# Message pass of a graph layer: one wide product and a sum in PSUM in place of three products and two adds, with the coefficients made per chunk in the first attention pass

## The diff under test

In the message pass one VectorE instruction makes all three products of a step in SBUF (1152 elements per partition), one makes all 3 x 96 scalar-times-coefficient values (ScalarE made a third of them), and one adds the first two products; the third product goes to TensorE as a further matmul of 128 columns per row tile into the same PSUM sums. The add to the table moves behind that add. Coefficients are no longer kept in PSUM; they lie in a ring beside the gathered rows, loaded per chunk by SyncE. They are computed per chunk, not per step, in the first attention pass: ScalarE makes 13 small copies and one store per turn of eight steps, VectorE two small instructions, in the first 66 turns. The tables ahead lose the attribute gathers, transposes and evictions; ScalarE takes over the eviction of the edge weights there. Two step records are merged into others.

```diff
 # tables ahead of the first node phase
-                for buf, tab in ((rows_d, "dst_t"), (rows_w, "ew_t"), (rows_a, "attr_t")):
+                for buf, tab in ((rows_d, "dst_t"), (rows_w, "ew_t")):
...
-                    for a in range(9):
-                        dst = ps[r][:, 3, :] if a == 8 else pa[2 * (n % 2) + a // 4][:, a % 4, :]
-                        last = pe.transpose(dst, rows_a[:, q, a * R + r * P:a * R + (r + 1) * P], ident[:, :])
-                    last.then_inc(tr, 1)
+                    pe.transpose(pw[r][:, 0, :], rows_w[:, q, e], ident[:, :]).then_inc(tr, 1)
...
-                    for col, a, w in single:
-                        act.activation(o_co[:, k % 2, :, col], at(a), ACT.Copy, scale=w).then_inc(coz, 1)
+                act.activation(wr[:, here].rearrange("p (n r) -> p n r", r=C)[:, :, r], pw[r][:, 0, :], ACT.Copy).then_inc(ew, 1)
 # first attention pass: ScalarE, once per step ch of turn g
+            def coefficients(g, ch):
+                if ch == 0:
+                    act.wait_ge(S["attr"][g % 2], 16 * (g // 2 + 1))
+                    if g >= 2:
+                        act.wait_ge(S["cst"][g % 2], 16 * (g // 2))
+                    for d, (_, _, (a, w)) in enumerate(double):
+                        act.activation(second[:, d, :], attr[:, g % 2, a, :], ACT.Copy, scale=w).then_inc(S["c2"], 1)
+                for col, a, w in single[2 * ch:2 * ch + 2]:
+                    act.activation(coef[:, g % 2, :, col], attr[:, g % 2, a, :], ACT.Copy, scale=w).then_inc(S["c1"], 1)
+                if ch == NCH - 1:
+                    act.wait_ge(S["c1"], len(single) * (g + 1))
+                    act.wait_ge(S["cd"], len(double) * (g + 1))
+                    act.nop(nofuse=True)
+                    act.dma_start(env["coef_d"][:, g * T:(g + 1) * T, :], coef[:, g % 2, :, :]).then_inc(S["cst"][g % 2], 16)
+                    attributes(g + 2)
 # first attention pass: VectorE, once per turn
+            def two_terms(g):
+                dve.wait_ge(S["c2"], len(double) * (g + 1))
+                for d, (col, (a, w), _) in enumerate(double):
+                    dve.scalar_tensor_tensor(out=coef[:, g % 2, :, col], in0=attr[:, g % 2, a, :], scalar=w, in1=second[:, d, :],
+                                             op0=ALU.mult, op1=ALU.add).then_inc(S["cd"], 1)
 # message pass: SyncE
+            def fetch(sp, t):
+                j = t % RING
+                sp.dma_start(co[:, j * C:(j + 1) * C, :], env["coef_d"][:, t * C:(t + 1) * C, :]).then_inc(cl[t % 4], 16)
 # message pass: ScalarE
-                        act.activation(vals[:, ch % 2, r, 0:D], hv[:, bass.ds(first + r, 1), :], ACT.Copy, scale=co[:, q, s, 12:13])
-                    for k in range(3):
-
-                        act.activation(vals[:, ch % 2, C - 1, D + k * MUL:D + (k + 1) * MUL], hv[:, bass.ds(first + (C - 1), 1), 0:MUL],
-                                       ACT.Copy, scale=co[:, q, s, 9 + k:10 + k])
+                        act.activation(vals[:, ch % 2, r, 0:D], hv[:, bass.ds(first + r, 1), :], ACT.Copy,
+                                       scale=co[:, bass.ds(first + r, 1), 12])
 # message pass: TensorE
                     for r in range(C):
+                        third = prod[:, ch % 2, r, :, 2, :]
+                        if r == C - 1:
+                            pe.matmul(agg[:, ch % 2, D + 96:MW], oh[:, ch % 2, r, :], third, start=False, stop=False)
                         last = pe.matmul(agg[:, ch % 2, 0:MW], oh[:, ch % 2, r, :], vals[:, ch % 2, r, :],
                                          start=(r == 0), stop=(r == C - 1))
+                        if r < C - 1:
+                            pe.matmul(agg[:, ch % 2, D + 96:MW], oh[:, ch % 2, r, :], third, start=False, stop=False)
 # message pass: VectorE
-                    for i in range(3):
-                        p = prod0[:, ch % 2, :, :, :] if i == 0 else \
-                            prod12[:, 2 * (ch % 2) + i - 1, 0:C * D].rearrange("p (r k u) -> p r k u", r=C, k=4)
-                        dve.tensor_tensor(p, hv[:, here, MUL + i * MUL:MUL + (i + 1) * MUL].unsqueeze(2)
-                                          .to_broadcast((P, C, 4, MUL)),
-                                          cp[:, q, s0:s0 + C, i:12:3].unsqueeze(3).to_broadcast((P, C, 4, MUL)),
-                                          ALU.mult).then_inc(pr, 1)
+                    dve.tensor_tensor(prod[:, ch % 2, :, :, :, :], by_vector, by_coef, ALU.mult).then_inc(pr, 1)
...
-                    dve.tensor_tensor(out, prod0[:, ch % 2, :, :, :].rearrange("p r k u -> p r (k u)"), flat(0), ALU.add).then_inc(p01, 1)
+                    dve.tensor_tensor(out, flat(0), flat(1), ALU.add).then_inc(rd, 1)
                     if before:
                         add_sums(*before, col)
-                    dve.wait_ge(p01, done(m, q, NCH, ch + 1))
-                    dve.tensor_tensor(out, out, flat(1), ALU.add).then_inc(rd, 1)
```

More of the change, by code:

```diff
@@ L76, in ring_groups, with coef_groups @@
     return ceil_div(nt, RING)
+def coef_groups(nt):
+    return ceil_div(nt * C, T)
 def slot_uses(nt, j):
@@ L129, in wigner_112, with build @@
     return r / np.linalg.norm(r)
-def build(nc, x_p, src_p, dst_t, dlast, ew_t, attr_t, weights, out):
+def build(nc, x_p, src_p, dst_t, dlast, ew_t, attr_p, weights, out):
     n_rows = x_p.shape[0]
@@ L137, in build @@
     SP = NBLK * P * C
-    assert NT + NBE <= MASK and n_rows == NBE * P and dst_t.shape[0] == NT + 1 and G >= 6 and NBE >= 4 and NT >= 6 * RING
+    assert NT + NBE <= MASK and n_rows == NBE * P and dst_t.shape[0] == NT + 1 and G >= max(6, coef_groups(NT) + 2) and NBE >= 4 and NT >= 6 * RING
     def scratch(name, shape, dt):
         return nc.dram_tensor(name, shape, dt, kind="Internal").ap()
-    coef_d = scratch("slot_coef", (P, SP, NCOEF), F32)
+    coef_d = scratch("chunk_coef", (P, coef_groups(NT) * T, NCOEF), F32)
     rec_d = scratch("step_records", (REC, NBLK, P), F32)
+    mrec_d = scratch("message_records", (1, NBLK * P), I32)
     kv_d = [scratch(f"kv{l}", (NBE * P, 2 * D), F32) for l in range(2)]
@@ L188, in step_tables @@
     dlr, wr, rec, lastr = env["dlr"], env["wr"], env["rec"], env["lastr"]
[L189 to L192, removed]
     R = C * P
@@ L221, in step_tables @@
         rows_w = sb("rows_w", [P, 2, R])
-        rows_a = sb("rows_a", [P, 2, 9 * R])
         rows_df = sb("rows_df", [P, R])
         rows_dl = sb("rows_dl", [P, R])
-        o_at = sb("o_at", [P, 9, P, C])
-        second = sb("second", [P, N_TWO, R])
-        o_co = sb("o_co", [P, 2, P * C, NCOEF])
+        mrec = sb("mrec", [1, NBLK * P], I32)
         ps = [c.enter_context(nc.psum_tensor(f"pt{i}", [P, 4, P], F32)) for i in range(3)]
-        pa = [c.enter_context(nc.psum_tensor(f"pa{i}", [P, 4, P], F32)) for i in range(4)]
+        pw = [c.enter_context(nc.psum_tensor(f"pw{i}", [P, 4, P], F32)) for i in range(3)]
         consts = sem("pre_consts"); consts0 = sem("pre_consts0"); dl_in = sem("pre_last"); cd = sem("pre_calc")
@@ L234, in step_tables @@
         rf = sem("pre_rowsf"); tr = sem("pre_tr"); ev = sem("pre_ev")
-        atc = sem("pre_attr"); coz = sem("pre_coef"); tw = sem("pre_two")
-        st = [sem(f"pre_store{q}") for q in range(2)]
+        mst = sem("pre_store"); ew = sem("pre_w")
         block = c.enter_context(nc.Block())
@@ L239, in step_tables @@
         B_READY = 18 + NBLK
[L242 to L246, removed]
         @block.gpsimd
@@ L276, in _ @@
                     .then_inc(bin_, 16)
[L277 to L283, removed]
+            sp.wait_ge(rp, 1)
+            sp.dma_start(env["mrec_d"], mrec[:, :]).then_inc(mst, 16)
+            sp.wait_ge(mst, 16)
         @block.tensor
@@ L312, in _ @@
                 k, r = n // C, n % C
+                here = slice(k * R, (k + 1) * R)
                 act.wait_ge(tr, n + 1)
[L314 to L323, removed]
-                    for col, a, w in single:
-                        act.activation(o_co[:, k % 2, :, col], at(a), ACT.Copy, scale=w).then_inc(coz, 1)
+                act.activation(wr[:, here].rearrange("p (n r) -> p n r", r=C)[:, :, r], pw[r][:, 0, :], ACT.Copy).then_inc(ew, 1)
         @block.vector
@@ L368, in _ @@
                 dve.tensor_copy(b_rows[:, w, :], ps[0][0:NBLK, w, :]).then_inc(br, 1)
-            two = 0
             for k in range(NBLK):
                 q = k % 2
-                dve.wait_ge(gat[q], 48 * (k // 2 + 1))
+                dve.wait_ge(gat[q], 32 * (k // 2 + 1))
                 if k:
@@ L383, in _ @@
                     dve.tensor_copy(dlr[:, here].rearrange("p (n r) -> p n r", r=C)[:, :, r], ps[r][:, 1, :]).then_inc(ev, 1)
[L384 to L397, removed]
             dve.wait_ge(bin_, 16 * REC)
@@ L406, in _ @@
                                      op0=ALU.mult, op1=ALU.add).then_inc(rp, 1)
+            dve.wait_ge(rp, 2)
```

(112 more changed lines are left out.)

31 lines of the change are left out of this document (11 added, 20 removed).

## What the kernel has to compute

```python
h = relu(layernorm(x));  x = x + two transformer convolutions (h, edge_weight)
h = relu(layernorm(x))                      # 32 scalars and 32 vectors of 3 per node
summand = _tensor_product(h[src], edge_attr_9, [w0, w1, w2, w3, w4])     # per edge
x = x + segment_sum(summand, dst) / sqrt(10)

def _tensor_product(x1, x2, weights):       # five paths (i1, i2, io)
    for k, (i1, i2, io) in enumerate(_INSTR):
        seg = einsum('uvw,ijk,eui,evj->ewk', weights[k], _W3J[k], x1s, x2s) * _NORM[k]
        out = out.at[:, e:f].add(seg)
```

## Where the time went without the edit

| | |
|---|---|
| time, 3 runs | 6924.04, 6927.66, 6929.2 us |
| profiled execution, its time / span | 6924.79 / 6923.1 us |
| TensorE matmul / weight load busy | 65% / 49% |
| VectorE busy | 86% |
| ScalarE busy | 56% |
| GpSimd busy | 68% |
| mean granted TensorE clock | 0.93 of full |

### One profiled run, no edit

How to read it: one execution, slowest core, us unless ns; L and a number is a source line. 1 busy time by engine, 2 the same in 40 slices (tenths; PEclk the granted TensorE clock), 3 DMA queues, 4 the chain that set the end, 5 groups by cost and what they waited for, 6 DMA issues and landing times. The chain is left out here.

```text
span 6923.1 us, 135353 instructions
## 1 busy us (share of the span) xinstructions
PE 4514.0 (65%) x26486; PEld 3369.9 (49%) x26486; DVE 5943.6 (86%) x16784; ACT 3872.1 (56%) x13083; POOL 4701.3 (68%) x4814
## 2 busy tenths in 40 slices
PE   4666667777777666666767777732565666666667
PEld 3455555566666545555655666631233333333336
DVE  4677788899999867778888999977889999999996
ACT  5333334444444223333444444447888999999995
POOL 2577777777777157777777777724777777777660
PEclk7788999999999878899999999977999999999999
DMA  5433333333333343333333333333222222222212
GB/s 203 142 101 101 103 102 102 103 104 104 104 104 104 93 130 101 102 103 103 103 103 102 103 105 104 104 97 105 59 60 61 59 61 61 60 61 61 56 49 77
DMA packets 311528, 650.82 MB, mean 94 GB/s; under 512 B 94408, under 2 KB 169687, under 8 KB 309450
## 3 DMA queue, kind: packets, MB, share of 16 engines
q0 software_dynamic: 217104, 581.09, 29.6%
q1 hardware_dynamic: 82394, 48.94, 2.4%
q10 hardware_dynamic: 11232, 12.47, 0.7%
HBM read 571.58 MB, written 70.59 MB: 93 GB/s over the span
## 5 line engine op out<-in xcount | busy, mean ns | idle before, releaser
L823 POOL DMA_INDIRECT e_kv<-kv,e_idx x3126 | 3098.4, 991 | 966.5 <-issue 913.0
L1456 PE MATMUL m_agg<-m_vals,m_oh 128*128 128x352 f32 x3708 | 1255.0, 475 | 965.0 <-DVE m_vals L1512 962.2
L823 POOL DMA_INDIRECT m_hv<-h_planar,m_idx x1563 | 1474.8, 944 | 519.2 <-issue 453.3
L985 PE MATMUL e_agg<-e_vals,e_ohf 128*128 128x136 f32 x7488 | 1260.4, 308 | 457.6 <-DVE e_vals L1140 412.6
L1456 PEld LDWEIGHTS m_agg<-m_vals,m_oh 128*128 128x128 f32 x3708 | 659.0, 191 | 1560.6 <-issue 1076.1
L1063 ACT ACTIVATE e_qw<-e_q_ps 128x12 f32<-128x12 f32 x1248 | 239.6, 192 | 2102.3 <-DVE e_prod L1123 2090.6
L985 PEld LDWEIGHTS e_agg<-e_vals,e_ohf 128*128 128x128 f32 x7488 | 1033.1, 204 | 639.9 <-ACT e_vals L1052 396.3
L975 PE MATMUL e_q_ps<-qtab,e_ohT 128*128 x7488 | 1167.4, 297 | 26.3 <-ACT e_ohT L1038 25.6
L1123 DVE TENSOR_TENSOR e_prod<-e_kv,e_q_ps 128x384 f32<-128x384 f32 x1248 | 680.7, 545 | 457.1 <-SPq L794 397.0
L975 PEld LDWEIGHTS e_q_ps<-qtab,e_ohT 128*128 128x128 f32 x7488 | 1048.0, 208 | 42.2 <-issue 40.4
L1495 DVE TENSOR_TENSOR m_prod<-m_hv,m_co_ps 128x384 f32<-128x384 f32 x1854 | 922.1, 555 | 118.0 <-SPq L794 65.3
(11 more groups left out here) (181 smaller groups left out, 5796.1 us busy)
## 6 DMA issues: line engine op xcount, KB each, us to landing
e_kv<-kv,e_idx POOLq DMA_INDIRECT x3126
kv<-n_kvs POOLq DMA_DIRECT2D x28, 896.0 KB, 4.9
m_hv<-h_planar,m_idx POOLq DMA_INDIRECT x1563
n_xin<-x_p SPq DMA_DIRECT2D x28, 448.0 KB, 4.2
skip<-n_kvs POOLq DMA_DIRECT2D x28, 448.0 KB, 5.5
n_sin<-skip SPq DMA_DIRECT2D x28, 448.0 KB, 4.9
slot_coef<-o_co SPq DMA_DIRECT2D x5, 2496.0 KB, 7.7
m_co<-slot_coef ACTq DMA_DIRECT2D x78, 156.0 KB
```

What stands on the lines that cost most here:

```text
L823: pool.indirect_dma_start(out=ring[:, s, :], out_offset=None, in_=table, in_offset=bass.IndirectOffsetOnAxis(ap=idx[:, q * RING * C + s:q ...
L985: last = pe.matmul(agg[:, ch % 2, 0:OW], ohf[:, ch % 2, r, :], vals[:, ch % 2, r, :], start=(r == 0), stop=(r == C - 1))
L1456: last = pe.matmul(agg[:, ch % 2, 0:MW], oh[:, ch % 2, r, :], vals[:, ch % 2, r, :], start=(r == 0), stop=(r == C - 1))
```

## Timing with the edit

The kernel now needs 0.91% more time.

The changed kernel takes 6988.19 us (median of 4 runs, 6984.68 to 6989.71) against 6925.85 us of the kernel before beside it: ratio 1.0091, 95% interval 1.0076 to 1.0106. It is slower by about 62 us.

A forecast was written before the change was run, and what follows sets the result against it. GpSimd's gathers were to bound the message pass almost to its end; 6928 - 90 (message pass) - 50 (tables ahead) + 17 (first attention pass) gave about 6805 us, stated as 6815 us, range 6765 to 6880 us.

The forecast's parts named there:

- GpSimd bounds the message pass once the step is shorter: Message pass: with 2.8 us steps, GpSimd's gathers bound it until 1.34 steps per chunk, almost the end.
- The pace of the gathers stays at 1.25 us: Message pass: each GpSimd gather takes 0.94 us plus a 0.31 us gap, three per chunk, so 3.75 us a chunk.
- The work of a step, 2.7 us on VectorE and 2.8 us on TensorE: Message pass: merged products give VectorE 2.7 us a step; six more matmuls at 0.13 us give TensorE 2.8 us.
- a step takes 2.8 us: Message pass: a step falls from 3.16 us to 2.8 us, moving the crossing from 1.19 to 1.34 steps per chunk.
- The message pass ends 90 us earlier: Message pass: its last add comes near 6715 us in place of 6804.9 us, about 90 us earlier.
- a backlog that the prediction expected to vanish: End of the message pass: the tail after the last gather, about 69 us before the change, is VectorE's backlog of steps.
- The tables ahead, 50 us less: Tables ahead of the first node phase: fewer transposes, evictions, copies and stores save some 5 us a round, about 50 us.
- The first attention pass costs 15 to 20 us: First attention pass: two small VectorE and thirteen ScalarE instructions per turn of eight steps add 15 to 20 us.
- The way it could end slower, TensorE setting a 3.3 us step: Message pass: matmuls at 0.22 us each, and the first attention pass losing 40 us, give about 6960 us; chance of slower 0.05.

## Review

### Why the prediction was wrong

The main cause: the change moved the coefficients that VectorE multiplies by from PSUM to SBUF, and a VectorE instruction that reads both inputs from SBUF holds back a GpSimd gather that starts under it until it ends. The mean gather of the message pass went from 0.944 to 1.077 us, its pace from 161 to 146 in 200 us, and GpSimd was the engine that bounded the pass. Each of the 618 products caught one of the 1563 gathers, and these 618 were stretched by 208.7 us in all; the others were not stretched. With the coefficients of the changed kernel copied to PSUM, and all else as changed but for the copy, the kernel took 6839.6 us in place of 6988.2 us; with VectorE's coefficients read from SBUF, and a wait that this needs, as the only edit, the kernel before went from 6921.0 to 7008.2 us.

Point by point:

- **GpSimd bounds the message pass once the step is shorter: right, and the reason why longer gathers cost time.** The prediction worked out that three gathers of 0.94 + 0.31 us per chunk would set the pass to its end. It does: VectorE idles 546 us ahead of its product after the change.
- **The pace of the gathers stays at 1.25 us: wrong. This is the step that failed.** The prediction took the duration of a gather as a constant of GpSimd. It measured 1.077 us plus the gap of 0.31 us, which over 1563 gathers is 209 us more. The profile of the kernel before had the sign of it. In its attention passes the mean gather was 991 ns at a median of 946 and a longest of 1508, in the message pass 944 at a longest of 1009, and the attention passes have a 0.55 us compare with both inputs in SBUF:

```profile
L823 POOL DMA_INDIRECT e_kv<-kv,e_idx x3126 | 3098.4, 991 | 966.5 <-issue 913.0
```

  In 600 us of them, 86 of the 108 gathers that began under that compare took longer than 0.97 us, and 6 of the 358 others. The prediction made no use of this.
- **The work of a step, 2.7 us on VectorE and 2.8 us on TensorE: sized right.** VectorE's instructions measured 1.355 us for the product (1.3 foreseen), 0.45, 0.55 and 0.52 us, and with no wait between them products started 2.55 us apart. TensorE took 2.68 us from the first matmul of a step to the end of its last.
- **So a step takes 2.8 us: too short.** Where the rows of several steps lay ready, products started 2.55 and 3.26 us apart in turn, as every second one waited 0.64 us for TensorE's sums of an earlier step. That is 2.90 us in the mean, and the prediction had put such waits at nothing:

```profile
5006.59 1.35 DVE L1502 TENSOR_TENSOR m_prod<-m_hv,m_co 128x1152 f32 x1
...
5009.85 1.36 DVE L1502 TENSOR_TENSOR m_prod<-m_hv,m_co 128x1152 f32 x1 [0.64 <-PE m_agg L1462]
...
5012.40 1.35 DVE L1502 TENSOR_TENSOR m_prod<-m_hv,m_co 128x1152 f32 x1
```

  With the coefficients copied to PSUM, 66 steps from 6300 to 6500 us took 3.03 us each; with no two-SBUF instruction left, 65 steps took 3.08 us each. Both have the copy and its wait in the step, and what these add was not isolated.
- **The message pass ends 90 us earlier: wrong, it takes 115 us more** (2169.6 against 2054.3 us). With the coefficients in PSUM it ran from 4697.6 us to 6721.1 us, 2023.5 us, 31 us under the kernel before. With no two-SBUF instruction left at all, the gathers ran at 0.944 us again, the pass took 2016.3 us and the kernel 6834.9 us, 20 us above the forecast of 6815 us. So about 153 of the 173 us between forecast and result go with the hold. But even then the pass was only 38 us shorter, not 90: it went on for 65 us behind the last gather, a backlog that the prediction expected to vanish. That the total came within 20 us all the same is in part luck: the tables ahead gave 13.5 us more than foreseen, the first attention pass cost less, and the forecast had been rounded up from 6805 us.
- **The tables ahead, 50 us less: right in direction, and somewhat small.** The first node phase starts at 36.5 us in place of 100.0 us, 63.5 us earlier.
- **The first attention pass costs 15 to 20 us: right in its sign, too large.** From the start of the first node phase to the message pass 7.7 us were added.
- **The way it could end slower, TensorE setting a 3.3 us step: the wrong mechanism for nearly the right time** (6960 us foreseen, 6988 us measured). That the two times lie so close is chance. The extra matmuls made TensorE's part of a step 2.68 us, not 3.3 us. Without them the kernel still took 6943.9 us and a gather 1.055 us. Without the coefficient loads after the first 16 chunks it took 6975.2 us and a gather 1.071 us.

The profile does not list this as a wait. The waits of the changed kernel between 5000 and 6600 us (engine, releaser: us in total, times, longest) give GpSimd only these, and "issue" is the fixed 0.3 us between gathers:

```profile
POOL m_hv L791 <- issue: 333.2, 1093, 0.3
POOL m_hv L791 <- SPq L766: 20.1, 66, 0.3
```

20.1 us of semaphore waits in 1600 us. The hold is inside the busy time of the gathers. What shows it is a mean above the median in the group, and a maximum far above both.

The Trainium skill states the rule in "SBUF — State Buffer": section "Who interferes with whom" sets two SBUF inputs of a VectorE instruction against a GpSimd instruction that reads SBUF, and section "Summary: rules for kernel authors" says that the second to issue fully blocks. The experiments agree on the condition (the same 1.36 us product, one input in PSUM: 174 gathers in it, none stretched) and on the block lasting to the end of the instruction (the stretched gather ended 0.81 us behind it). They do not agree that it works in both orders: no product was held by a gather that had started first, as all 618 lasted between 1346 and 1386 ns.

### What to carry to other kernels

Where GpSimd issues gathers and bounds a stage, look at where VectorE's two inputs lie before merging or moving anything: an operand in PSUM kept these gathers at 0.944 us, the same operand in SBUF cost 149 us of 6988 in the changed kernel and 87 us in the kernel before. If two SBUF inputs can't be avoided, short instructions cost less than one long one here (6937.5 us with three products of 384 elements, 6988.2 us with one of 1152). And before a duration is carried over to a changed kernel as a constant, compare its maximum with its median in every stage of the profile; where they lie apart, find out first what runs beside the long ones.

### What the runs showed of the hardware that was not expected

- A gather is open to the hold only near its start. One that began 0.07 us ahead of the 1.35 us product took 0.94 us though it ran beside it nearly all its time; 614 of the 618 counted in a product were stretched, by 0.34 us in the mean.
- The hold goes one way here: the 618 products lasted between 1346 and 1386 ns, so no gather held one of them back.
- Two-SBUF instructions with no gap between them mostly let a gather in between, but not always: with three products, the 288-element product and the add in a row, 4 of 449 gathers waited through to the end of the row and took about 2.37 us. What decides it stays open.
- The attention passes of the kernel before pay the same price already: 3126 gathers at a mean of 991 ns are about 147 us over 944 ns each, and 126 us of it lie in the 730 gathers that began under the two-SBUF compare. Whether moving one input of that compare helps was not tried.
